# Attention on one core: the values' products of two key tiles taken together, TensorE's sums one tile later

### What does this kernel compute?

```python
xn = _layernorm(xe, norm_w, norm_b)      # four slices of the tokens, e = 0..3
m = d // 2 ** e                          # slice e uses the first m features
q = einsum('bnm,dm->bnd', xn[..., :m], q_w[:, :m]) + q_b      # k, v likewise
...
attn = einsum('bhqd,bhkd->bhqk', q, k) * scale
attn = softmax(attn, axis=-1)
attn_out = einsum('bhqk,bhkd->bhqd', attn, v)
...
out = einsum('bnm,om->bno', attn_out[:, sl, :m], o_w[:m, :m]) + o_b[:m]
outs.append(pad(out) + x[:, sl, :])
```

### What does the change do?

The values' products of tiles kt - 2 and kt - 1 stand together behind the scores of every even kt; TensorE's sums stand behind the scores of the odd kt. Behind an odd kt there are thus no values' products. Tiles 14 and 15 of a task have their values' products behind kt = 0 of the next task and their sums behind kt = 1. The number of matmuls is the same.

```diff
-                        if kt >= 1:
-                            values(g, kt - 1)
-                            if kt - 1 in by_pe(g):
-                                sums(g, kt - 1)
-                        elif g:
-                            values(g - 1, KT - 1)
-                            sums(g - 1, KT - 1)
+
+                        of, tiles = (g, (kt - 2 - kt % 2, kt - 1 - kt % 2)) if kt > 1 else (g - 1, (KT - 2, KT - 1))
+                        for tile in tiles if of >= 0 else ():
+                            if kt % 2 == 0:
+                                values(of, tile)
+                            elif tile in by_pe(of):
+                                sums(of, tile)
                         if kt == TOTAL_AT and g:
                             total(g - 1)
...
                 for g in range(TASKS):
                     turn(g)
-                values(TASKS - 1, KT - 1)
-                sums(TASKS - 1, KT - 1)
+                for tile in (KT - 2, KT - 1):
+                    values(TASKS - 1, tile)
+                for tile in (KT - 2, KT - 1):
+                    sums(TASKS - 1, tile)
                 total(TASKS - 1)
```

### What did one profiled run look like?

How to read it: one execution, slowest core, us unless ns; L and a number is a source line. 1 busy time by engine, 2 the same in 40 slices (tenths; PEclk the granted TensorE clock), 3 DMA queues, 4 the chain that set the end, 5 groups by cost and what they waited for, 6 DMA issues and landing times.

```text
span 1614.0 us, 33358 instructions
## 1 busy us (share of the span) xinstructions
PE 1522.9 (94%) x13184; PEld 1024.3 (63%) x13184; DVE 1194.3 (74%) x2796; ACT 902.7 (56%) x1778; POOL 811.7 (50%) x368
## 2 busy tenths in 40 slices
PE   4899999999999999987799999999999999999997
PEld 4788888888888888765455555545555555455532
DVE  3567777788787887778688877887888888868820
ACT  3545555555555554432466666666666666656664
POOL 4011111211021100102498789878988797877885
PEclk9999999999999999997799999999999999989999
DMA  6003335332322322253566585476665855766433
GB/s 132 19 19 97 85 84 123 97 84 80 86 60 73 84 77 64 79 148 108 135 144 147 138 196 122 95 187 157 133 144 118 200 127 128 170 140 148 108 77 72
DMA packets 96955, 180.99 MB, mean 112 GB/s; under 512 B 25132, under 2 KB 58976, under 8 KB 85600
## 3 DMA queue, kind: packets, MB, share of 16 engines
q1 hardware_dynamic: 84848, 105.81, 24.3%
q0 software_dynamic: 11568, 73.01, 22.1%
q10 hardware_dynamic: 384, 0.03, 0.0%
HBM read 68.73 MB, written 47.97 MB: 72 GB/s over the span
## 4 chain that ended last, share of the span: by engine, by line
PE 50%; ACT 1%; DVE 0%; issue 0%; POOLq 0%; ACTq 0%; DVEq 0%
PE ab L1598 17%; PE ab L1543 15%; PE ab L1511 13%; PE ab L1571 2%; PE ab L1555 2%; PE ab L1525 1%; ACT probs L1662 1%; PE ab L1518 0%; DVE res L1763 0%; POOLq L1393 0%; DVE wide L1742 0%; DVE inv_rows L1748 0%; ACT wide L1640 0%; ACTq L1661 0%; DVE inv L1744 0%
## 5 line engine op out<-in xcount | busy, mean ns | idle before, releaser
L1662 ACT ACTIVATE probs<-ab 128x512 f32<-128x512 f32 x960 | 498.8, 602 | 292.1 <-PE ab L1598 290.2
L1726 DVE TENSOR_REDUCE part_max<-ab 128x1 f32<-128x512 f32 x888 | 550.7, 681 | 122.3 <-PE ab L1511 121.2
L1705 POOL TENSOR_TENSOR prob_sum<-prob_sum,probs 128x2048 f32<-128x2048 f32 x118 | 548.9, 4652 | 51.2 <-ACT probs L1662 29.4
L1598 PE MATMUL ab<-qs,ks 98*128 98x512 f32 x960 | 406.4, 429 | 9.8 <-ACT probs L1662 5.0
L1511 PE MATMUL ab<-ks,qs 96*128 96x512 f32 x888 | 361.0, 407 | 0.0
L1598 PEld LDWEIGHTS ab<-qs,ks 98*128 98x128 f32 x960 | 182.4, 191 | 231.2 <-ACT probs L1662 120.6
L1543 PE MATMUL ab<-probs,vs 128*32 128x512 f32 x1920 | 257.4, 608 | 0.0
L333 POOL TENSOR_SCALAR resid<-h,res_scale,shift 128x256 f32<-128x256 f32 x64 | 35.0, 560 | 399.0 <-DVE shift L1000 376.1
L1511 PEld LDWEIGHTS ab<-ks,qs 96*128 96x128 f32 x888 | 170.7, 192 | 36.6 <-DVE part_max L1726 8.9
L138 POOL DMA_INDIRECT emb<-in_emb,index x64 | 62.6, 978 | 245.4 <-PE tb L502 229.7
L1033 DVE TENSOR_TENSOR attn_t<-four,mask 128x512 f32<-128x512 f32 x128 | 82.3, 684 | 26.7 <-PE four L574 25.1
(11 more groups left out here) (179 smaller groups left out, 2637.7 us busy)
## 6 DMA issues: line engine op xcount, KB each, us to landing
probs<-probs POOLq DMA_DIRECT2D x59, 1024.0 KB, 6.9
ks<-scr_hi SPq DMA_DIRECT2D x76, 256.0 KB, 5.8
scr_hi<-hi SPq DMA_DIRECT2D x52, 256.0 KB, 3.1
scr_lo<-lo SPq DMA_DIRECT2D x52, 256.0 KB, 3.1
ks<-scr_lo SPq DMA_DIRECT2D x38, 256.0 KB, 6.1
vs<-scr_v SPq DMA_DIRECT2D x35, 256.0 KB, 7.2
scr_v<-v SPq DMA_DIRECT2D x16, 512.0 KB, 4.1
qs<-scr_hi SPq DMA_DIRECT2D x120, 64.0 KB, 6.3
```

Source lines behind the costliest of these rows:

```text
L1598: pe.matmul(out[:, :], ks[slot[load_of[g][j]]][0:NEG, kt * P:kt * P + P], qs[g % 3][0:NEG, j * 512:j * 512 + 512], start=True, stop=True)\
L1662: act.activation(probs[:, kt % RING, j * 512:j * 512 + 512], score_bank[i % 3][:, :], ACT.Exp, scale=SCALE).then_inc(sem("unit_emptied"), 1)
L1705: pool.tensor_tensor(acc, other, probs[:, kt % RING, :], ALU.add)\
L1726: dve.tensor_reduce(part_max[:, r % 2, qt, j:j + 1], max_bank[units(g, i) % 3][:, :], AX.X, ALU.max)\
```

### How long did it take before?

| what | us |
|---|---|
| median of three runs | 1616.89 |
| the profiled execution, its time and its span | 1615.7, 1614.0 |
| PE busy, share of the span | 1522.9 (94%) |
| DVE busy | 1194.3 (74%) |
| chain that ended last: PE | 50% (L1598 17%, L1543 15%, L1511 13%) |
| DVE reductions L1726, 888 of them | 550.7; four of a tile take 2.48 |
| PE's weight loads of L1511 waited for L1726 (800 to 1560 us) | 8.9, 43 times |
| PE, from one matmul of scores or maxima to the next | 0.23 to 0.24 |
| DVE behind each 16th reduction (L1732 to L1736), start to end | 0.52 |
| DVE at kt = 3: transpose L1742, reciprocal L1744 | 0.70, 0.25 |
| DVE at kt = 5: transpose L1748 | 0.70 |
| last task: scores wait for ScalarE in each tile | 0.28; a tile 2.67 |

### What was expected?

TensorE was taken to set the pace; VectorE waits against saved switches gave 2.4 us more a task in thirteen tasks, 0.8 in the first, plus the last: 35 us together, so 1651 us, 8 times in 10 between 1630 and 1673.

### Did it help?

New time over old: 1.0261, so slower.

The changed kernel takes 1657.36 us (median of four runs, 1654.09 to 1658.23) against 1615.20 for the kernel before beside it (four runs, the three of above among them): a ratio of 1.0261, with a 95% interval of 1.0231 to 1.0292. It is 42 us slower.

The account below looks back on a forecast made before the run.

Parts of the forecast that it names:

- The saved switches: TensorE in the softmax attention: pairing removes seven switches between matmul kinds a task, about 0.3 us each, 2.2 us a task.
- The waits: TensorE waits for VectorE's 0.62 us reductions with eight maxima units in a row and three banks: 4.6 us more a task.
- The interruptions: Other VectorE work between a pair's two tiles raises its wait: 1.3 us (3-4), 1.4 (5-6), 0.7 twice; clean pairs 0.3.
- The sum: Net 2.4 us more a task in thirteen tasks, 0.8 in the first, with the last task and end 35 us together.
- The sums only change places: TensorE's sums of tiles 14 and 15 only change places, so no switch is saved there.
- GpSimd has slack: GpSimd's merges start a tile later but have slack; no time was added for them.
- The other side: Free banks absorb VectorE's extra work, waits stay under half the forecast, switches win: about 1600 us; faster by over 0.5%: 0.09.

### Why was the prediction right?

The forecast was slower, 1651 us in a range of 1630 to 1673; measured were 1657.36, so direction and range held. Main cause of the outcome: with the values' products of two key tiles taken together, TensorE makes the scores of two tiles in a row, and with them eight units of the maxima (scores of a later task, from which VectorE takes each row's maximum) at a pace of one in 0.47 us that VectorE's reductions (0.62 us each, with three banks between) don't keep. Most of these runs of eight also have other VectorE work in their middle. TensorE then waits for a free bank. The number that shows it: with the reductions cut to half of their columns the changed order took 1621.8 us, 35.5 of the 42 us less, while the old order with the same cut gained only 3.

Point by point, in a middle task. A pair such as 3-4 is two tiles of 128 keys whose scores follow each other without values' products between. How long TensorE needs from the first scores of a pair to the values' products, as measured in the changed kernel, beside the same stretch in a run where reductions and GpSimd's additions were halved and a pair hardly waits (3-4, 5-6 and 15-0 have a wait there too, and the clean 7-8, 9-10 and 7-8 are taken for them, in this order):

| tiles | what VectorE has in the middle | changed, us | unhindered, us | wait | forecast |
|---|---|---|---|---|---|
| 3-4 | transpose, reciprocal | 5.20 | 3.93 | 1.27 | 1.3 |
| 5-6 | small reductions, transpose | 5.48 | 4.13 | 1.35 | 1.4 |
| 7-8 | nothing | 4.34 | 3.93 | 0.41 | 0.3 |
| 9-10 | small reductions | 4.89 | 4.13 | 0.76 | 0.7 |
| 13-14 | small reductions | 5.11 | 4.22 | 0.89 | 0.7 |
| 15-0 | nothing | 4.35 | 3.93 | 0.42 | 0.3 |
| sum | | | | 5.1 | 4.6 stated (the terms add up to 4.7) |

- **The saved switches.** Forecast were 0.3 us for each of seven pairs, 2.2 us a task. A clean pair without waits (reductions and additions halved) measured 5.78 us against 6.12 for two single tiles, 0.34 us or 2.4 a task. The term held. In that run the kernel took 1594.2 us, 1.0% less than the kernel before with nothing halved. Single tiles were run with halved reductions only; a middle task at full clock took 53.7 us there and 52.9 with pairs and both halved, so pairs are ahead by some 0.9 us a task; whether single tiles would gain anything from halved additions was not run. The Trainium skill (TensorE: Matmul & The Clock Gate, "The mechanism") says that TensorE pulls a weight load ahead of running matmuls where their rows don't conflict or a background buffer takes it. The trace agrees between scores, where a load starts 0.23 us ahead of its matmul (1027.23 for the one at 1027.46); behind values' products it starts together with it (both 1027.12). How much of the 0.34 us of a pair is that late load was not measured.

```profile
1027.12 0.19 PEld L1598 LDWEIGHTS ab<-qs,ks 98*128 98x128 f32 x1 [0.84 <-issue]
1027.23 0.19 PEld L1511 LDWEIGHTS ab<-ks,qs 96*128 96x128 f32 x1
```

- **The waits.** 5.1 us a task against 4.6 forecast. The term was sized slightly too small, by 0.1 to 0.2 us in pairs 7-8, 13-14 and 15-0. In pair 15-0 the forecast came close by luck: it expected 0.3 us for VectorE, but the pair takes 4.35 us also with the reductions and additions halved (1046.71 to 1051.06 there), so nothing of its 0.42 us is VectorE's. TensorE's first unit of a task finds its score bank still in use by ScalarE (0.33 us), a wait that the prediction hadn't seen, and VectorE catches up meanwhile.
- **The interruptions.** The prediction gave the four pairs with other VectorE work in their middle most of the waits, and they have 4.3 of the 5.1 us; over the 0.41 us of a clean pair it is 2.6 us, about half of all. A run agrees: with VectorE's inversion and second transpose moved by one tile, so that they stand behind a run of eight and not in its middle, the kernel took 1636.8 us, 20.6 less.
- **The sum.** It gave 35 us and 42.4 were measured in the profiled executions, every term too small: 2.4 us for each of thirteen tasks against 2.74 (4.4 us in all), 0.8 us in the first task against 2.75 up to the first copy of the output bank (0.98 of them the wait for the row of maxima, which wasn't in the sum, and 0.4 from before the softmax attention), and 3.0 us for the last task and the end, which is what 35 leaves, against 4.0.
- **The sums only change places.** Right: that part of the change alone took 1612.1 us beside 1611.4.
- **GpSimd has slack.** True for the change (ScalarE waited 2.7 us for it instead of 1.9), but the slack was thinner than said. With the reductions halved the kernel took 1622 us and ScalarE waited 13.6 us for GpSimd; halving its additions too brought 1594 us, some 10 of these 28 us by a higher mean clock (an estimate). When the values' products came later still, behind the odd tiles, ScalarE waited 65.7 us for GpSimd and the kernel took 1678.8, also at a lower mean clock (0.956 against 0.968).
- **The other side,** about 1600 us if the waits were under half of the forecast: they weren't. The only run near that time, 1594 us, had VectorE's reductions and GpSimd's additions halved, and doesn't separate the two.

### What carries over to other kernels?

When an order is changed so that an engine makes the same units in longer runs, count the banks by pace: unit i may start when the consumer is done with unit i minus the number of banks, and what else the consumer does inside the run counts for most of its time (0.95 us of it added 0.86 us of waiting to a pair here, 0.52 us added 0.35). A block of other work between short runs isn't only a switch to be saved; it is the time in which the slower engine catches up. And a limit that shows 2 us of waits can still be the next one once the first is gone: here the next step was 28 us. Look at the granted clock of each stretch before such a step is put down to waits alone.

### What did the runs show of the hardware?

Sixteen column-tiled fp32 matmul records take 1.85 us in one block and two blocks of eight 2 x 1.00 us. The granted clock is not the same in tasks of the same work: in the kernel before, one had 0.89 and took 61.6 us, where one like it (1167.38 to 1222.83) took 55.5 at 1.00. The loader's idle time for the maxima (95.8 us) was more than twice the 42 us lost, since a late load is partly hidden: three waits of the loader in the pair 3-4, 0.18 and twice 0.30 us,

```profile
1029.24 0.19 PEld L1511 LDWEIGHTS ab<-ks,qs 96*128 96x128 f32 x1 [0.18 <-DVE part_max L1728]
...
1029.84 0.19 PEld L1511 LDWEIGHTS ab<-ks,qs 96*128 96x128 f32 x1 [0.30 <-DVE part_max L1728]
...
1030.43 0.19 PEld L1511 LDWEIGHTS ab<-ks,qs 96*128 96x128 f32 x1 [0.30 <-DVE part_max L1728]
...
1031.89 0.19 PEld L1511 LDWEIGHTS ab<-ks,qs 96*128 96x128 f32 x1 [1.16 <-DVE part_max L1728]
```

held up their matmuls by little: from the scores matmul at 1029.58 to that at 1030.77 it is 1.19 us for four starts, where four at full pace take 0.94, so 0.25 us were lost for 0.60 of idle loader. Of the last wait, 1.16 us, more came through: its matmul starts 1.12 us behind the one before where 0.235 is the rule, 0.89 us lost.
